# A graph-attention layer and an edge maximum on one core: other VectorE operations for the one-hot tiles, an older batch's finish moved ahead of them, and the offsets next to the scores

### What is the reference?

```python
h = jnp.maximum(_layernorm(x), 0.0)
# layer 0: graph attention, 4 heads of 32
Wh = (h @ W).reshape(N, 4, 32)
e = (Wh . a_src)[:, None, :] + (Wh . a_dst)[None, :, :]
e = jnp.where(e >= 0, e, 0.2 * e)
e = jnp.where(adj[:, :, None] > 0, e, -9e15)
attention = softmax(e, axis=1)
x = x + elu(einsum('ijh,jhd->ihd', attention, Wh))
h = jnp.maximum(_layernorm(x), 0.0)
# layer 1: maximum over the neighbours, 0 for a row without any
x = x + where(any neighbour, max over neighbours of h, 0)
```

### Which lines change?

The comparison that makes `Rm` now has a constant bound: ScalarE scales the distance by 1/n of its row (`per_n`), so one VectorE operation covers several units, in two operations for each batch of three or more units. `near` holds a whole batch in place of two units. The comparison becomes a stage of its own, `one_hot_rows`, behind `finish_rest`. The index takes four operations in place of six, the edge's place in its row is subtracted once for each run of units of equal size, and the ELU takes one operation in place of two (its -1 is added where the second stage writes its rows). `tri` carries 0.5 on its diagonal, so that the offsets come out centred. On TensorE `offsets(k+1)` stands behind `scores_by_row(k-1)` of turn `k`, ahead of that turn's last two packs.

```diff
-        near = sbl("near", [P, NN, MAXB * P], F16)
+        near = sbl("near", [P, SIZE * P], F16)
...
             def distances(k):
                 for u in range(len(plan.batches[k])):
-                    n, B = plan.unit0[k] + u, plan.batches[k][u][5]
+                    at, B = plan.off[k][u] * P, plan.batches[k][u][5]
                     act.wait_ge(mid_ready, k + 1)
-                    if n >= NN:
-                        act.wait_ge(r_ready, n - NN + 1)
-                    nc.scalar.activation(near[:, n % NN, 0:B * P], iota2[:, 0:B * P], ACT.Abs, bias=mid[:, u:u + 1], scale=0.5).then_inc(near_ready, 1)
+                    if k:
+                        act.wait_ge(r_ready, plan.unit0[k])
+                    nc.scalar.activation(near[:, at:at + B * P], iota2[:, 0:B * P], ACT.Abs, bias=mid[:, u:u + 1],
+                                         scale=per_n[:, u:u + 1]).then_inc(near_ready, 1)
...
+            offsets(0)
             for k in range(NBT + 2):
-                if k < NBT:
-                    offsets(k)
                 max_back(k - 2)
...
+                pack_to(words_done(k, 3))
+                if k + 1 < NBT:
+                    offsets(k + 1)
                 pack_to(words_free(k, 3))
...
+                if k:
+                    dve.wait_ge(near_ready, plan.unit0[k])
+                dve.wait_ge(x_ready, k + 1)
+                n = mark(V.tensor_scalar(per_n[:, 0:nu], Xk[:, :, K + 1], 0.5, None, ALU.max))
+                need(n)
+                mark(V.reciprocal(per_n[:, 0:nu], per_n[:, 0:nu]))
+                n = ch.n
...
-                V.scalar_tensor_tensor(out=mid[:, 0:nu], in0=Xk[:, :, K + 1], scalar=-0.5, in1=off, op0=ALU.mult, op1=ALU.subtract
+                V.scalar_tensor_tensor(out=mid[:, 0:nu], in0=off, scalar=-2.0, in1=per_n[:, 0:nu], op0=ALU.mult, op1=ALU.mult
                                        ).then_inc(mid_ready, 1)
-                n = mark(V.tensor_copy(Xk[:, :, K], off))
-                m = mark(V.tensor_scalar(half_n[:, 0:nu], Xk[:, :, K + 1], 0.5, None, ALU.mult))
+                n = mark(V.scalar_tensor_tensor(out=Xk[:, :, K], in0=Xk[:, :, K + 1], scalar=-0.5, in1=off, op0=ALU.mult, op1=ALU.add))
...
-                need(m)
-                for u in range(nu):
-                    B = batch[u][5]
-                    n = plan.unit0[k] + u
-                    at = plan.at[k] + plan.off[k][u]
+            def one_hot_rows(k):
+                batch = plan.batches[k]
+                nu = len(batch)
+                for us in ([range(nu)] if nu < 3 else [range(0, nu // 2), range(nu // 2, nu)]):
+                    B0 = plan.off[k][us[0]]
+                    B1 = plan.off[k][us[-1]] + batch[us[-1]][5]
+                    dve.wait_ge(near_ready, plan.unit0[k] + us[-1] + 1)
+                    V.tensor_scalar(Rm[:, plan.at[k] + B0:plan.at[k] + B1, :].rearrange("p b q -> p (b q)"), near[:, B0 * P:B1 * P], 1.0, None,
+                                    ALU.is_lt).then_inc(r_ready, len(us))
                     yield
-                    dve.wait_ge(near_ready, n + 1)
-                    V.tensor_scalar(Rm[:, at:at + B, :].rearrange("p b q -> p (b q)"), near[:, n % NN, 0:B * P], half_n[:, u:u + 1], None,
-                                    ALU.is_lt).then_inc(r_ready, 1)
...
-                for u, unit in enumerate(batch):
-                    ub = slice(plan.block0[k] + plan.off[k][u], plan.block0[k] + plan.off[k][u] + unit[5])
-                    n = mark(V.tensor_tensor(kq[:, ub], qpos[:, 0:unit[5]], meta[:, ub, 0], ALU.subtract))
+                for B, run in itertools.groupby(range(nu), lambda u: batch[u][5]):
+                    run = list(run)
+                    nr, b0 = len(run), plan.block0[k] + plan.off[k][run[0]]
+                    ub = slice(b0, b0 + nr * B)
+                    n = mark(V.tensor_tensor(kq[:, ub].rearrange("p (u b) -> p u b", u=nr),
+                                             qpos[:, 0:B].rearrange("p (o b) -> p o b", o=1).broadcast_to([P, nr, B]),
+                                             meta[:, ub, 0].rearrange("p (u b) -> p u b", u=nr), ALU.subtract))
...
-                yield from apart(V.tensor_scalar(line(ex[:, 0:nt, :]), line(ex[:, 0:nt, :]), 1.0, -1.0, ALU.min, ALU.add))
-                yield from apart(V.tensor_tensor(line(xs[:, g, :]), line(ex[:, 0:nt, :]), line(xs[:, g, :]), ALU.add))
+                yield from apart(V.scalar_tensor_tensor(out=line(xs[:, g, :]), in0=line(ex[:, 0:nt, :]), scalar=1.0,
+                                                        in1=line(xs[:, g, :]), op0=ALU.min, op1=ALU.add))
...
                 together(*when(plan.tiles(k - 3), finish_rest, k - 3))
+                together(*when(new, one_hot_rows, k))
                 take_words(k, 1)
```

More of the change, by code:

```diff
@@ L1 @@
+import itertools
 from contextlib import ExitStack
@@ L450, in edge_path @@
     NA = 6
-    NN = 2
     wh_table = nc.dram_tensor("wh_table", [N, WX], F32).ap()
@@ L509, in edge_attention @@
         mid = sbl("mid", [P, U])
-        half_n = sbl("half_n", [P, U])
+        per_n = sbl("per_n", [P, U])
         part = sbl("part", [P, max(len(b) * b[0][4] for b in plan.batches)])
@@ L515, in edge_attention @@
         sq = sbl("sq", [P, RING, H])
-        jq = sbl("jq", [P, 5, SIZE])
+        jq = sbl("jq", [P, 3, SIZE])
         e = sbl("e", [P, RING, H])
@@ L652, in _ @@
             ch.step(nc.gpsimd.memset(tri[:, :], 1.0))
-            nc.gpsimd.affine_select(out=tri[:, :], in_=tri[:, :], compare_op=ALU.is_gt, fill=0.0,
+            ch.step(nc.gpsimd.affine_select(out=tri[:, :], in_=tri[:, :], compare_op=ALU.is_ge, fill=0.0,
+                                            base=0, pattern=[[1, P]], channel_multiplier=-1))
+            nc.gpsimd.affine_select(out=tri[:, :], in_=tri[:, :], compare_op=ALU.not_equal, fill=0.5,
                                     base=0, pattern=[[1, P]], channel_multiplier=-1).then_inc(consts, 1)
@@ L1134, in rows_of_edges @@
                     mark(V.tensor_copy(Xh[h][:, :, own:wide] if h < 2 else s3b[:, 0:nu, :], s_k))
+                need(n)
                 dve.wait_ge(off_done, k + 1)
                 off = ps[:, 2, 512 - nu:512]
-                if k:
-                    dve.wait_ge(near_ready, plan.unit0[k])
-                V.scalar_tensor_tensor(out=mid[:, 0:nu], in0=Xk[:, :, K + 1], scalar=-0.5, in1=off, op0=ALU.mult, op1=ALU.subtract
+                V.scalar_tensor_tensor(out=mid[:, 0:nu], in0=off, scalar=-2.0, in1=per_n[:, 0:nu], op0=ALU.mult, op1=ALU.mult
                                        ).then_inc(mid_ready, 1)
-                n = mark(V.tensor_copy(Xk[:, :, K], off))
-                m = mark(V.tensor_scalar(half_n[:, 0:nu], Xk[:, :, K + 1], 0.5, None, ALU.mult))
+                n = mark(V.scalar_tensor_tensor(out=Xk[:, :, K], in0=Xk[:, :, K + 1], scalar=-0.5, in1=off, op0=ALU.mult, op1=ALU.add))
                 if plan.free_after[k] >= 0:
@@ L1193, in edges @@
                 yield from apart(V.tensor_reduce(jq[:, 0, 0:S], pr, AX, ALU.add))
-                mark(V.tensor_scalar(high[:, bl].bitcast(I32), jq[:, 0, 0:S].bitcast(I32), 255 << 23, None, ALU.bitwise_and))
-                n = mark(V.tensor_copy(jq[:, 1, 0:S].bitcast(I32), jq[:, 0, 0:S]))
-                m = mark(V.tensor_scalar(jq[:, 2, 0:S].bitcast(I32), jq[:, 0, 0:S].bitcast(I32), 23, None, ALU.logical_shift_right))
+                n = mark(V.tensor_scalar(high[:, bl].bitcast(I32), jq[:, 0, 0:S].bitcast(I32), 255 << 23, None, ALU.bitwise_and))
+                m = mark(V.tensor_scalar(jq[:, 1, 0:S].bitcast(I32), jq[:, 0, 0:S].bitcast(I32), 23, 9,
+                                         ALU.logical_shift_right, ALU.logical_shift_left))
                 yield
                 need(n)
[L1200 to L1203, removed]
+                yield from apart(V.scalar_tensor_tensor(out=jq[:, 2, 0:S], in0=jq[:, 0, 0:S], scalar=-float((127 + 9) * C),
+                                                        in1=high[:, bl], op0=ALU.add, op1=ALU.subtract))
+                need(m)
+                V.scalar_tensor_tensor(out=idx[:, bl], in0=jq[:, 1, 0:S].bitcast(I32), scalar=float((127 + 9) * C),
+                                       in1=jq[:, 2, 0:S], op0=ALU.max, op1=ALU.add).then_inc(idx_ready, 1)
             def scores(k):
@@ L1505, in _ @@
                         if r == F - 1:
-                            V.tensor_tensor(rows_out[:, t, :], pl[:, 0, :], xs[:, t, :], ALU.add).then_inc(out_ready, 1)
-                    else:
-                        V.tensor_tensor(rows_out[:, t, :], o, xs[:, t, :], ALU.add).then_inc(pool_used, 1)
+                            V.scalar_tensor_tensor(out=rows_out[:, t, :], in0=pl[:, 0, :], scalar=-1.0, in1=xs[:, t, :],
+                                                   op0=ALU.add, op1=ALU.add).then_inc(out_ready, 1)
+                    else:
+                        V.scalar_tensor_tensor(out=rows_out[:, t, :], in0=o, scalar=-1.0, in1=xs[:, t, :],
```

(1 more changed line is left out.)

### Where does the old version spend its time?

The page is one execution under the profiler, slowest core; times in us unless marked ns, Lnnn a source line. Parts: engine busy times, 40 slices in busy tenths (PEclk is TensorE's granted clock), DMA queues, the critical chain, the costliest instruction groups (busy, mean ns, idle before and its releaser), DMA issues. The chain is left out here.

```text
span 630.9 us, 9162 instructions
## 1 busy us (share of the span) xinstructions
PE 366.5 (58%) x2522; PEld 279.5 (44%) x2522; DVE 362.5 (57%) x1433; ACT 222.6 (35%) x721; POOL 330.1 (52%) x359
## 2 busy tenths in 40 slices
PE   2855858657929292744517074416666666566665
PEld 1631423353526261444517074215555555555555
DVE  7977858935837391777338457315544444445555
ACT  1721412304222241343314033315444445444554
POOL 7936246171645357175724411656666666556660
PEclk9967768787959586675858586557667676766668
DMA  8939999975987766021211100111122212222221
GB/s 305 418 106 380 406 368 387 374 290 202 380 298 304 273 275 236 6 61 33 67 27 43 36 26 25 54 42 47 44 51 52 55 51 56 55 59 55 60 59 37
DMA packets 27860, 96.20 MB, mean 152 GB/s; under 512 B 6624, under 2 KB 13152, under 8 KB 19616
## 3 DMA queue, kind: packets, MB, share of 16 engines
q1 hardware_dynamic: 15360, 71.51, 28.5%
q0 software_dynamic: 9344, 19.75, 12.7%
q10 hardware_dynamic: 3104, 4.33, 1.9%
HBM read 89.14 MB, written 6.42 MB: 151 GB/s over the span
## 5 line engine op out<-in xcount | busy, mean ns | idle before, releaser
L687 POOL DMA_INDIRECT G<-wh_table,idx x146 | 147.6, 1011 | 113.0 <-DVE idx L1203 71.5
L1398 POOL DMA_INDIRECT G<-h_table,idx x146 | 138.0, 945 | 85.0 <-PE psf L1443 36.4
L1484 DVE TENSOR_TENSOR_SCAN S<-Fl,S,psf 128x128 f32<-128x128 f32 x107 | 51.1, 478 | 90.1 <-PE psf L1443 58.5
L840 PE MATMUL psf<-adjf,packw 128*128 128x512 f16 x256 | 75.4, 438 | 26.0 <-DMA adjf<-in_adj_dram 17.1
L1435 PE MATMUL psf<-dg,ones 128*128 128x128 bf16 x146 | 41.5, 285 | 82.5 <-issue 60.8
L1458 PE MATMUL psf<-Sb,OL 128*128 128x128 f32 x292 | 83.7, 385 | 0.2 <-DVE rows_out L1508 0.2
L1458 PEld LDWEIGHTS psf<-Sb,OL 128*128 128x128 f32 x292 | 69.1, 291 | 0.5 <-issue 0.4
L1422 ACT COPY Sb<-psf 128x128 f32<-128x128 f32 x146 | 39.6, 271 | 68.1 <-remote 47.7
L749 ACT ACTIVATE near<-iota,mid 128x384 f16<-128x384 int16 (+4 forms) x39 | 24.9, 686 | 106.9 <-DVE mid L1140 71.3
L1435 PEld LDWEIGHTS psf<-dg,ones 128*128 128x128 bf16 x146 | 18.7, 128 | 95.5 <-issue 94.2
L1408 ACT ACTIVATE dg<-identb,keep 128x128 bf16<-128x128 bf16 x146 | 59.9, 411 | 2.6 <-PEq L470 2.6
(11 more groups left out here) (162 smaller groups left out, 687.6 us busy)
## 6 DMA issues: line engine op xcount, KB each, us to landing
adjf<-in_adj_dram SPq DMA_DIRECT2D x64, 1024.0 KB
G<-wh_table,idx POOLq DMA_INDIRECT x146
G<-h_table,idx POOLq DMA_INDIRECT x146
out_dram<-rows_out SPq DMA_DIRECT2D x32, 64.0 KB
wh_table<-OQ ACTq DMA_DIRECT2D x7, 272.0 KB, 8.0
h_table<-h1b ACTq DMA_DIRECT2D x3, 384.0 KB
xsf<-in_x_dram SPq DMA_DIRECT2D x2, 512.0 KB, 9.7
xsf<-in_x_dram SPq DMA_DIRECT2D x2, 256.0 KB, 4.6
```

Of the source, the lines that this page charges most:

```text
L687: pool.indirect_dma_start(G[:, plan.at[k] + b, :], None, wh_table, bass.IndirectOffsetOnAxis(ap=idx[:, n:n + 1], axis=0)).then_inc(gathere ...
L840: nc.tensor.matmul(o, packw[:, k, :], bits, start=(k == 0), stop=False)
L1398: pool.indirect_dma_start(G1[:, n % NG, :], None, h1_table, bass.IndirectOffsetOnAxis(ap=idx[:, n:n + 1], axis=0)).then_inc(found[n % NG], 16)
L1484: V.tensor_tensor_scan(S[:, n % 5, :], Fl[:, n % 3, :], ps[:, 1 + n % 2, 0:P], start, ALU.mult, ALU.max).then_inc(scan_done, 1)
```

### How long did it take before?

| what | before |
|---|---|
| median of three runs, lowest | 632.31 us, 628.82 us |
| the profiled execution: its own time, its span | 632.65 us, 630.9 us |
| PE busy (matmuls) | 366.5 us (58%), x2522 |
| VectorE (DVE) busy | 362.5 us (57%), x1433 |
| ScalarE (ACT) busy | 222.6 us (35%), x721 |
| GpSimd (POOL) busy | 330.1 us (52%), x359 |
| DMA | 96.20 MB, mean 152 GB/s |

### What did the forecast say?

VectorE's chain from one index to the next was taken to set the pace from 45 to 397 us. Its savings summed to 16 us at most, about 11.5 us after losses to the adjacency's stream: 619 us, between 604 and 635.

### What happened to the run time?

New time over old: 1.0089, so slower.

The changed kernel took 636.69 us as the median of 29 runs (632.35 to 641.77), the kernel before 632.07 us on the same occasions (29 runs, lowest 625.73, one of 970.18 and the others up to 637.16). The ratio is 1.0089, with a 95% interval of 1.0065 to 1.0113: the change made the kernel 0.9% slower. All ratios here compare fast runs alone, those at most 1.5% above the fastest of the same kernel, so that this one is not the quotient of the two medians (1.0073). The profiled execution of the changed kernel took 632.96 us (span 631.4 us), which is at the low end of its runs and only 0.3 us above the profiled execution of the kernel before. Its second stage starts its gathers at 397.3 us, where the kernel before started them at 397.4 us. So the two traces show where the saved work went, but not the 0.9%.

The account below looks back on a forecast made before the run.

Parts of the forecast that it names:

- What leaves this chain can come off the end: 45 to 397 us: VectorE's chain from one index to the next sets the pace, so work removed there shortens the kernel.
- these 71.5 us: 45 to 397 us: GpSimd, which gathers, stood idle this long in ten waits for the index VectorE makes.
- Idle time ahead of the comparison, 6.7 us: VectorE idle before the one-hot comparison, mostly for ScalarE's distances; should nearly go with `finish_rest` put between.
- The operations' own times: VectorE savings: comparison some 4.5 us, places about 2, ELU about 3, index another 3; the reciprocal costs 3 us.
- the sum: All VectorE savings less the reciprocal's cost: 16 us at most, about 11.5 us after an expected loss.
- The DMA share of 0.97: 45 to 100 us: the adjacency's stream bounds this stretch, so a shorter chain gains nothing there.
- The way to a slower kernel that was named: `offsets(k+1)` holds TensorE's packs back until `extract(k+1)` is done, the adjacency's stream runs dry in several batches: 646 us.
- Within 2%: Whole kernel: time within 2% of before, chance 0.48, against 0.43 for faster by over 2% and 0.09 for slower.

### Why was the prediction wrong?

The forecast was 619 us; the kernel took 636.69 us, 0.9% more than before. Two things have to be told apart: why 13.1 us less work on VectorE gave nothing, and why the kernel became slower.

It gave nothing because the work was saved where it cost no time, beside the gathers. In the profiled execution of each kernel the gathers of the ten batches took 189.0 us before and 189.7 us after. While they ran VectorE was busy 104.1 us before and 91.0 us after; in the nine gaps from a batch's last gather to the next batch's first it was busy 88.0 us before and 90.5 us after, and these gaps took 121.5 and 122.9 us.

It became slower with one part of the change, the one-hot comparison moved behind the older batch's finish. With that stage put back in its old place the changed kernel took 631.14 us, a ratio to the kernel before of 0.9992; with that move alone made to the kernel before the ratio was 1.0079, almost the 1.0089 of the whole change. With that move alone VectorE was busy 89.2 us beside the gathers and 98.4 us in the gaps: work went from beside the gathers to behind them. The move is not the only way to a loss, though: with the other operations alone, the offsets too in their old place, the ratio was 1.0051 (1.0008 to 1.0094).

What VectorE waits for beside the gathers is mostly TensorE: while gathers run, TensorE's results become visible late. VectorE's wait ahead of the masked maxima, which reads the scores, grew from 22.3 to 73.1 us. That the gathers are the reason is shown: in the two batches whose gathers were left out the scores were read 0.1 us behind their end, in the batches after them, with gathers, 4.3 and 15.5 us behind it. When the gathers were made to wait for the scores, the scores came on time, but the next results of TensorE, the selected rows, came late until the gathers were over, and the kernel took 665.46 us.

Why the move makes these results later is shown in part only. `select` on TensorE starts when the one-hot tiles are there. With the finish done ahead of the tiles TensorE starts later, and the index, which starts the gathers, follows sooner behind it. In the changed kernel the scores of the batch before ended 8.9 to 10.8 us behind the first gather in five turns, where four of the five had 6.1 to 8.0 us before. But this place alone does not decide how late they are read: with the comparison put back they ended 8.0 to 9.8 us behind in four of these turns and were read 2.3 to 7.9 us later, and with the move alone scores that ended 6.5 us behind were read 19.3 us later. What decides it stays open.

Point by point:

- **"What leaves this chain can come off the end"** is the step that failed. That GpSimd's idle time for the index is VectorE's work was read rightly for the most part: in these 71.5 us VectorE was busy 59.2 us. But the chain from one index to the next is longer than these waits. Its first part runs beside the gathers, and there VectorE waits for TensorE's results, which the gathers hold up; what is saved in that part only makes the wait longer. With the other operations alone, both moves undone, VectorE's busy time was 350.5 us, 12.0 us less than before; 8.9 us of this came from beside the gathers and 2.9 us from the gaps, the gaps took 121.6 us as against 121.5, and the ratio was 1.0051.
- **Idle time ahead of the comparison, 6.7 us, "should nearly go"** with `finish_rest` put between: in the changed kernel it did not. Over all forms it was 8.3 us before and 7.4 us after. With the move alone it did fall, to 2.2 us; the comparison that covers several units has to wait for the last of their distances. And the stage put between is what costs the time, so this term had the wrong sign.
- **The operations' own times** were named rightly and saved more than forecast: the sum has 9.5 us for them, the rest of its 16 us being the idle time. The one-hot comparison fell from 13.3 to 7.5 us, the ELU from 9.2 to 5.6 us, the places from 3.7 to 1.8 us, the index by two operations that took 1.7 us each over the ten batches, and the reciprocal with its maximum costs 1.5 us more than the old halving, where 3 us were set down: 13.2 us in sum, and 13.1 us were measured. (The sum's 11.5 us lead to 619 us from the profiled span of 630.9 us; from the time of 632.31 us they lead to 621 us.)
- **The gain behind the wait is real.** In the turn of batch 8, where both kernels wait for late scores, VectorE took 15.3 us from the maxima's start to the next index before (324.76 to 340.02) and 12.9 us after (328.88 to 341.75). But the wait now stands ahead of the maxima in eight turns, in place of five, and more of the turn's work stands behind it.
- **The DMA share of 0.97** was named as what would eat a part of the gain. It is not what took the gain: it fell to 0.90.
- **The way to a slower kernel that was named**, packs held behind the offsets, was not the main cause: with the offsets back in their old place the ratio stayed at 1.0068. The offsets did what they were moved for: VectorE's idle time ahead of the operation that reads them fell from 21.2 to 0.0 us. A part of what was named did come: VectorE's waits for the packed words grew from 18.3 to 31.8 us, and with the offsets back they were 22.8 us. So the wait was moved more than removed.
- **"Within 2%"** was given the largest chance, 0.48, and came, but not for a reason that the prediction gives: not a part of the gain was lost, but all of it.

A reading of records that would have pointed to it before: a matmul's recorded end is not when its result may be read. The Trainium skill, page "Perfetto Trace Analysis", section "Tensor Engine Instruction (MATMUL, LD_WEIGHTS)", says that the profiler estimates TensorE's end times, and that the semaphore follows only when PSUM has acknowledged the write. The trace agrees that a record's end and the release of its reader are two things: the scores' record ends at 274.39 us, and their reader starts at 289.72 us, 15.3 us later. The kernel before had "remote" waits of 20.3 and 22.3 us on such results, and the prediction did not ask what they waited for.

### What carries over to other kernels?

When the engine that makes an index waits, in the trace, on results of another engine, and those results come late while the transfers of the last index land, shortening its work only moves the wait. Before a saving is added to a sum, split the work between what runs beside the transfers and what runs after them: here 13.1 us were saved beside the gathers and nothing behind them. Ask of each stage what it starts: an operation that is put behind another one delays all that it feeds, and here the 8.3 us of waiting in all that the move was to fill were worth less than what the later start cost: with the move alone the kernel was 0.8% slower. A wait that the profile gives to no releaser is worth a look before a sum is made: compare the producer's recorded end with the reader's start, and see what else was going on in between.

### What did the runs show of the hardware?

TensorE's results came up to 15.5 us late in the changed kernel while indirect gathers ran back to back at one per 1.25 us, and 0.1 us late in batches without them. In one turn of the run whose gathers wait for the scores, matmuls, which else follow each other within 0.12 us (36 of the scores in 4.13 us), were issued singly or in pairs, mostly 0.7 us or twice that apart. There the delay ended with the gathers: the selected rows were read 3.1 us behind the end of the last gather's issue (322.67 to 325.78 us). It does not always last so long: in the changed kernel the scores were read 1.6 to 3.0 us behind that end in the turns of batches 2, 3, 7 and 8, but 0.5 to 9.9 us ahead of it in those of batches 4, 5, 6 and 9. Where the results are held was not found. The Trainium skill, page "SBUF — State Buffer", section "Who interferes with whom", says that PE and ACT never wait on anyone there, and that a DMA never contends with a compute engine. The traces here show TensorE's results delayed in turns with gathers and on time in turns without; whether that happens at the SBUF or elsewhere no run here shows, and the measured delay is what decides for a plan.
